# Parts of the output weights made during the attention, and the last head divided inside the output projection

**Trace summary.** One profiled execution on the slowest core, in us unless ns is written; L12 is line 12 of the kernel. 1 busy time (PEld: TensorE's weight loads), 2 busy tenths in 40 slices (PEclk: granted clock), 3 DMA queues, 4 the chain that ended last, 5 costly groups with the idle time before them and its releaser, 6 DMA issues. The chain is left out here.

```text
span 896.2 us, 12251 instructions
## 1 busy us (share of the span) xinstructions
PE 774.5 (86%) x4089; PEld 620.1 (69%) x4089; DVE 491.6 (55%) x890; ACT 331.2 (37%) x706; POOL 361.2 (40%) x363
## 2 busy tenths in 40 slices
PE   4950898878786699986999999996999999999998
PEld 3630676766675478864677767775876888888886
DVE  5880677666575877748456666665335233322233
ACT  3421543333331444434454455552441312333221
POOL 1015677777772122006454555520221233443231
PEclk9985799899899799995999999998998999999999
DMA  8526798988984200001000000003030011100003
GB/s 192 193 69 176 233 325 274 302 276 279 309 248 152 96 0 1 0 0 48 1 2 15 16 17 16 16 16 110 1 86 13 1 48 47 47 14 32 0 1 115
DMA packets 53058, 84.84 MB, mean 95 GB/s; under 512 B 22875, under 2 KB 26971, under 8 KB 53008
## 3 DMA queue, kind: packets, MB, share of 16 engines
q0 software_dynamic: 12512, 41.61, 15.0%
q1 hardware_dynamic: 35102, 38.56, 13.7%
q10 hardware_dynamic: 5394, 4.03, 1.5%
HBM read 72.32 MB, written 11.87 MB: 94 GB/s over the span
## 5 line engine op out<-in xcount | busy, mean ns | idle before, releaser
L1967 DVE SCALAR_TENSOR_TENSOR X<-psum,gates,X 128x512 f32<-128x512 f32 x80 | 60.1, 751 | 146.8 <-PE psum L1999 146.8
L969 PE MATMUL psum<-G,onehot 128*128 128x260 f32 x468 | 117.6, 415 | 11.0 <-DVE G L871 11.0
L154 POOL DMA_INDIRECT G<-source_table,sources x109 | 106.0, 973 | 43.5 <-issue 39.5
L969 PEld LDWEIGHTS psum<-G,onehot 128*128 128x128 f32 x468 | 96.3, 208 | 29.4 <-DVE G L871 13.1
L1886 POOL TENSOR_TENSOR hid_lo<-hid,hid_hi 128x1024 fp32r<-128x1024 f32 (+1 forms) x24 | 48.3, 2029 | 136.5 <-ACT hid_hi L1919 136.5
L1916 ACT ACTIVATE hid<-psum,b_col 128x512 f32<-128x512 f32 (+1 forms) x48 | 29.5, 615 | 149.5 <-PE psum L1986 136.2
L1500 DVE TENSOR_REDUCE part_max<-psum 128x1 f32<-128x512 f32 (+1 forms) x112 | 61.5, 581 | 35.5 <-PE psum L1583 25.0
L1602 PE MATMUL psum<-Qs,K_hi 128*128 128x256 f32 (+3 forms) x176 | 75.6, 433 | 3.0 <-ACT PT L1467 2.7
L1583 PE MATMUL psum<-K_hi,Qs 128*128 128x512 f32 (+2 forms) x144 | 66.0, 517 | 8.5 <-DVE part_max L1500 4.7
L1618 PE MATMUL psum<-w_stage,Vs 128*128 128x512 f32 (+1 forms) x192 | 72.4, 473 | 0.1
L871 DVE TENSOR_TENSOR G<-G 128x512 f32<-128x512 f32 x109 | 68.6, 696 | 0.9 <-ACT G L913 0.9
(11 more groups left out here) (267 smaller groups left out, 1711.3 us busy)
## 6 DMA issues: line engine op xcount, KB each, us to landing
w_stage<-in_L_ffn_W_dram SPq DMA_DIRECT2D x16, 512.0 KB, 4.6
targets_row<-target_table SPq DMA_DIRECT2D x12, 416.0 KB, 11.5
held<-sums SPq DMA_DIRECT2D x13, 260.0 KB
sums<-flush SPq DMA_DIRECT2D x13, 260.0 KB, 3.8
source_table<-row SPq DMA_DIRECT2D x10, 260.0 KB, 2.1
sums<-zeros ACTq DMA_DIRECT2D x1, 2600.0 KB, 9.5
QT<-inverse_row SPq DMA_DIRECT2D x7, 320.0 KB, 3.7
out_dram<-X SPq DMA_DIRECT2D x4, 512.0 KB
```

The costliest lines, as they stand in the source:

```text
L154: nc.gpsimd.indirect_dma_start(G[0:ne, t, :], None, source_table, bass.IndirectOffsetOnAxis(ap=sources[0:ne, n:n + 1], axis=0)).then_inc(g ...
L969: last = nc.tensor.matmul(psN[b][i], onehot[o][0:ne, t, :], G[b][0:ne, t, i * HALF:(i + 1) * HALF], start=(t == 0), stop=(t == nt - 1))
L1967: nc.vector.scalar_tensor_tensor(X[:, t, :], psE[t % NO][:, :], gates[:, t, bass.ds(e, 1)], X[:, t, :], ALU.mult, ALU.add).then_inc(mixed, 1)
```

**Starting point.**

| | before |
|---|---|
| median of three runs | 897.32 us (897.18 to 900.44) |
| profiled execution, its own time | 897.97 us |
| its span | 896.2 us |
| PE busy | 774.5 us (86%) |
| DVE busy | 491.6 us (55%) |
| ACT busy | 331.2 us (37%) |
| PE busy from 612.0 to 620.6 us | 0.98 us of 8.60 |
| granted clock from 612.0 to 620.6 us | 0.85 |
| PE busy from 620.6 to 660.0 us | 37.20 us of 39.40 |
| start of the fourth and fifth product of the projection | 644.68 and 651.82 us |

**Reference program.**

```python
q, k, v = hx @ Wq, hx @ Wk, hx @ Wv          # by head, (8, 1250, 64)
q, k = _l2norm(q) * sqrt(64) * qn_g, _l2norm(k) * sqrt(64) * kn_g
scores = einsum('bhqd,bhkd->bhqk', q, k) * 64 ** -0.5      # causal mask
attn = softmax(scores, axis=-1)
o = einsum('bhqk,bhkd->bhqd', attn, v)
y = o.transpose(0, 2, 1, 3).reshape(b, n, d) @ Wo
gate = softmax(y @ gate_W + gate_b, axis=-1)
hid = gelu(einsum('bnd,edf->bnef', y, W1) + b1)
eo = einsum('bnef,efd->bned', hid, W2) + b2
out = einsum('bned,bne->bnd', eo, gate)
```

**Modification.** In the last slot of the attention ScalarE copies Wo in four pieces of 128x512 to its high part, behind the exponentials of key tiles 1, 3, 5 and 7, and VectorE makes the low part after them. Both lie in two tiles that the projection of the heads, the first set of head buffers and later the second experts' weights share. VectorE divides only the first chunk (512 columns) of the last head in the attention; columns 512 to 1279 are divided from PSUM in the output projection, 256 columns ahead of each of its parts 2 to 4. The projection's own products move to PSUM banks 0 to 4, and TensorE waits for the gate's low weights in the gate's product instead of ahead of the loop.

```diff
@@ -113,12 +113,16 @@
             sum_edges(nc, sem, bank, bases, passes, source_table, window_table, target_table, sums, added, carrier,
                       G, G_ahead, sources, relative, iota_row, gathered, gathered_ahead, stage, (Wv, Wk, Wq),
                       columns, cols_loaded, (ln_g, ln_b, qn_g, kn_g), S, sums_loaded)
+        shared = [sb(f"parts_shared{i}", [P, 2 * NP], F32R) for i in range(2)]
+        Wo_parts = [tile[:, 0:KC * D].rearrange("p (c n) -> p c n", c=KC) for tile in shared]
         with ExitStack() as heads:
             QT, KT = (heads.enter_context(nc.sbuf_tensor(name, [P, KC, NP], F32)) for name in ("QT", "KT"))
             V = heads.enter_context(nc.sbuf_tensor("V", [P, NT, D], F32))
-            project_heads(nc, sem, carrier, bank, X, S, ident, sums, QT, KT, V, stage, columns, sums_loaded,
+            project_heads(nc, sem, carrier, bank, X, S, ident, sums, QT, KT, V, stage, columns, sums_loaded, Wo_parts,
+                          [tile[:, KC * D:KC * D + KC * P].rearrange("p (c n) -> p c n", c=KC) for tile in shared],
                           [room[:, NT * ROW + i * D:NT * ROW + (i + 1) * D] for i in range(3)])
-            attend(nc, sem, psum, ident, QT, KT, V, OT, sum_rows, stage[1:3], sums_row, inverse_row, weights_ahead, wo_loaded, Wo, masks)
+            attend(nc, sem, psum, ident, QT, KT, V, OT, sum_rows, stage[1:3], sums_row, inverse_row, weights_ahead, wo_loaded, Wo, masks,
+                   [tile[:, i * NP:(i + 1) * NP] for tile in shared for i in range(2)], Wo_parts)
 
         F = W1.shape[2]
...
@@ -993,12 +997,12 @@
         rstd = [sb(f"ln_rstd{b}", [P, 1]) for b in range(2)]
         eps = sb("ln_eps", [P, 2])
         g_col, b_col, qn_col, kn_col = columns
-        W_hi = [sb(f"Wqkv_hi{m}", [P, KC, D], F32R) for m in range(3)]
+        W_hi = high_parts + [sb("Wqkv_hi2", [P, KC, D], F32R)]
         W_lo = [sb(f"Wqkv_lo{m}", [P, KC, D], F32R) for m in range(3)]
         Hn = [sb(f"qkv_Hn{b}", [P, D]) for b in range(2)]
         HT = [sb(f"qkv_HT{b}", [P, KC, P]) for b in range(2)]
-        HT_hi = [sb(f"qkv_HT_hi{b}", [P, KC, P], F32R) for b in range(2)]
-        HT_lo = [sb(f"qkv_HT_lo{b}", [P, KC, P], F32R) for b in range(2)]
+        HT_hi = [first_rows[0], sb("qkv_HT_hi1", [P, KC, P], F32R)]
+        HT_lo = [first_rows[1], sb("qkv_HT_lo1", [P, KC, P], F32R)]
         x1 = [sb(f"x1_{b}", [P, D]) for b in range(2)]
         length = [sb(f"length{b}", [P, 2, H]) for b in range(2)]
...
@@ -1297,10 +1302,10 @@
         assert NPC % REGIONS == 0 and NK % 2 == 0
         SLOTS = [(h, c) for h in range(H) for c in range(NC)]
 
-        Q = [sb(f"Qs{b}", [P, NP], F32R) for b in range(2)]
-        K_hi = [sb(f"K_hi{b}", [P, NP], F32R) for b in range(2)]
-        QM = [sb(f"queries_maxima{b}", [P, NP], F32R) for b in range(2)]
-        K_lo = [sb(f"K_lo{b}", [P, NP], F32R) for b in range(2)]
+        Q = [first_set[0], sb("Qs1", [P, NP], F32R)]
+        K_hi = [first_set[1], sb("K_hi1", [P, NP], F32R)]
+        QM = [first_set[2], sb("queries_maxima1", [P, NP], F32R)]
+        K_lo = [first_set[3], sb("K_lo1", [P, NP], F32R)]
         Vs = [sb(f"Vs{b}", [P, NT, P]) for b in range(2)]
         width = [max(len(tiles) for tiles in CHUNKS if k <= tiles[-1]) * P for k in range(NT)]
...
@@ -1351,6 +1358,7 @@
 
         FIRST_COLUMNS = [(0, CQ * P), (CQ * P, NP)]
         RESULT_STEP = [1, 1, 2]
+        WO_STEPS = [1, 3, 5, 7]
         ROW_AFTER = [1, 2, 2]
         TURN_STEP = [1, 3, 1]
         PIECE_STEPS = [(0, 2), (4, 5), (1, 6)]
@@ -1452,6 +1460,12 @@
                     nc.scalar.activation(OT[rows, h // 2, q0:q0 + n], psO[chunk_no(h, c) % 2][rows, 0:n], ACT.Copy)
                     nc.scalar.activation(sum_rows[one, q0:q0 + n], psO[chunk_no(h, c) % 2][one, 0:n], ACT.Copy).then_inc(o_read, 1)
 
+                def high_weights(i):
+                    if i == 0:
+                        act.wait_ge(wo_loaded, 16)
+                        act.wait_ge(keyed, NK * (H - 1))
+                    nc.scalar.activation(Wo_hi[:, i, :], Wo_raw[:, i, :], ACT.Copy).then_inc(wo_hi_ready, 1)
+
                 rows, others = halves(0)
                 for q0, q1 in FIRST_COLUMNS:
                     nc.scalar.activation(Q[0][rows, q0:q1], QT[rows, 0, q0:q1], ACT.Copy).then_inc(first_staged, 1)
@@ -1467,6 +1481,8 @@
                         nc.scalar.activation(PT[s % 2][kt][:, lo:hi], psK[n % 2][:, lo:hi], ACT.Exp).then_inc(weighed, 1)
                         if s >= 2 and kt == RESULT_STEP[c] and SLOTS[s - 2][0] < H - 1:
                             results(*SLOTS[s - 2])
+                        if s == len(SLOTS) - 1 and kt in WO_STEPS:
+                            high_weights(WO_STEPS.index(kt))
 
             @block.vector
             def _(dve):
@@ -1521,16 +1537,18 @@
                     dve.wait_ge(inverse_spread, 16 * (h + 1))
                     nc.vector.tensor_tensor(OT[rows, h // 2, :], OT[rows, h // 2, :], inverse[rows, :], ALU.mult).then_inc(divided, 1)
 
-                def last_results(c):
-                    h, n = H - 1, len(CHUNKS[c]) * P
+                def last_results():
+                    h, n = H - 1, len(CHUNKS[0]) * P
                     rows, others = halves(h)
-                    q0, ps = CHUNKS[c][0] * P, psO[chunk_no(h, c) % 2]
-                    dve.wait_ge(attended, chunk_no(h, c) + 1)
-                    if c > 0:
-                        dve.wait_ge(o_read, chunk_no(h, c))
+                    ps = psO[chunk_no(h, 0) % 2]
+                    dve.wait_ge(attended, chunk_no(h, 0) + 1)
                     nc.vector.reciprocal(last_inverse[rows, 0:n], ps[others, 0:n]).then_inc(last_inverted, 1)
-                    dve.wait_ge(last_inverted, c + 1)
-                    nc.vector.tensor_tensor(OT[rows, h // 2, q0:q0 + n], ps[rows, 0:n], last_inverse[rows, 0:n], ALU.mult).then_inc(o_read, 1)
+                    dve.wait_ge(last_inverted, 1)
+                    nc.vector.tensor_tensor(OT[rows, h // 2, 0:n], ps[rows, 0:n], last_inverse[rows, 0:n], ALU.mult).then_inc(o_read, 1)
+
+                def low_weights(i):
+                    dve.wait_ge(wo_hi_ready, i + 1)
+                    nc.vector.tensor_tensor(Wo_lo[:, i, :], Wo_raw[:, i, :], Wo_hi[:, i, :].bitcast(F32), ALU.subtract)
 
                 rows, others = halves(0)
...
@@ -1557,11 +1575,11 @@
                     if c == 2 and h >= 2:
                         divide(h - 2)
                 divide(H - 3)
-                last_results(0)
+                last_results()
                 invert_sums(H - 2)
+                for i in range(KC):
+                    low_weights(i)
                 divide(H - 2)
-                last_results(1)
-                last_results(2)
 
             @block.tensor
...
@@ -1661,20 +1679,24 @@
 
         STEP = 2 * P
         NS = NP // STEP
-        Wo_hi, Wo_lo = sb("Wo_hi", [P, KC, D], F32R), sb("Wo_lo", [P, KC, D], F32R)
+        Wo_hi, Wo_lo = Wo_parts
+        LAST, SUMS = slice(DH, 2 * DH), slice(0, DH)
+        FIRST_LEFT = 4 * P // STEP
+        results_left = psum[:, 5 * 512:5 * 512 + NP - 4 * P]
+        inverse = sb("last_inverse", [P, STEP])
         OT_hi, OT_lo = sb("OT_hi", [P, KC, NP], F32R), sb("OT_lo", [P, KC, NP], F32R)
         gW = sb("gate_weights", [P, KC, H])
         gW_hi, gW_lo = sb("gate_hi", [P, KC, H], F32R), sb("gate_lo", [P, KC, H], F32R)
         gb_col = sb("gate_bias", [H, 1])
 
         gate_loaded = sem("gate_loaded")
-        wo_hi_ready, wo_lo_ready = sem("wo_hi_ready"), sem("wo_lo_ready")
+        left_inverted, left_divided = sem("left_inverted"), sem("left_divided")
         gate_hi_ready, gate_lo_ready = sem("gate_hi_ready"), sem("gate_lo_ready")
         ot_hi_ready, ot_lo_ready = sem("ot_hi_ready"), sem("ot_lo_ready")
         y_made, y_hi_ready, y_lo_ready = sem("y_made"), sem("y_hi_ready"), sem("y_lo_ready")
         logits_made, logits_read = sem("logits_made"), sem("logits_read")
 
-        psY, psL = bank[2:6], bank[6]
+        psY, psL = bank[0:4], bank[4]
         yT_hi, yT_lo = yT
 
...
             def _(act):
-                act.wait_ge(wo_loaded, 16)
-                nc.scalar.activation(Wo_hi[:, :, :], Wo_raw[:, :, :], ACT.Copy).then_inc(wo_hi_ready, 1)
                 def part(n):
                     cols = bass.ds(n * STEP, STEP)
+                    if not isinstance(n, int):
+                        act.wait_ge(left_divided, n - (FIRST_LEFT - 1))
                     nc.scalar.activation(OT_hi[:, :, cols], OT[:, :, cols], ACT.Copy).then_inc(ot_hi_ready, 1)
 
...
@@ -1737,8 +1759,17 @@
 
             @block.vector
             def _(dve):
+                def divide(n):
+                    left = bass.ds((n - FIRST_LEFT) * STEP, STEP)
+                    nc.vector.reciprocal(inverse[LAST, :], results_left[SUMS, left]).then_inc(left_inverted, 1)
+                    dve.wait_ge(left_inverted, n - (FIRST_LEFT - 1))
```

(36 more changed lines are left out.)

**Predicted.** TensorE was taken to set the time before and after a 7.62 us idle gap. Savings of 6.2 + 2.0 + 1.1 = 9.3 us, less 0.3 us for added copies, gave 888.4 us, 80% range 886.3 to 892.0.

**After the run.** The edit saved 1.0% of the run time.

| | before | after |
|---|---|---|
| median time | 897.25 us (895.98 to 900.44, 6 runs) | 888.26 us (885.76 to 891.08, 6 runs) |
| ratio of the times | | 0.9895, 95% interval 0.9871 to 0.9919 |
| span of the profiled execution | 896.2 us | 886.5 us |
| end of the last value matmul | 612.95 | 612.46 |
| TensorE idle up to the projection's first matmul | 7.63 us | 1.42 us |

A forecast was written before the change was run, and what follows sets the result against it.

The forecast's parts named there:

- idle time of TensorE between the attention and the output projection: Between attention and projection: VectorE's last two chunks and the weight copy leave TensorE's path, saving 6.2 us.
- The first product: Start of the output projection: full clock and no wait for the low weights make it about 2 us shorter.
- The copies in the attention: Last attention slot: four ScalarE copies of about 0.48 us mostly fit between exponentials; 0.3 us charged.
- The step that failed: Output projection's loop: VectorE gains 2.2 us per 7.14 us pass, results have a pass of slack, TensorE should not stall.
- The gate's wait: Output projection: TensorE's 1.42 us wait for the gate's low part moves behind a product, saving 1.1 us.

The follow-up runs named there:

- 16 fillers: The kernel before with 16 further TensorE matmuls of 512 columns, which nothing reads, behind its last value matmul: 898.20 us, ratio 0.9980 to 1.0021.

**Why the prediction was right, and the step that missed.**

The prediction gave 888.4 us (886.3 to 892.0), and the kernel takes 888.26 us instead of 897.25. The parts of the gain are read from one execution of each kernel, over the stretch from the end of the attention's last value matmul to the first matmul of the experts' block: 49.28 us before, 40.56 us after.

**The main cause of the 9.0 us is the idle time of TensorE between the attention and the output projection, 7.63 us before and 1.42 us after: 6.21 of the 8.72 us by which the stretch is shorter.** It was the sum of two pieces of work on other engines: VectorE's last two chunks of head 7, which ended 4.4 us behind TensorE, and ScalarE's copy of the output weights, 1.91 us. The prediction took 6.2 us for both, and 6.21 us are measured. With the weights made ahead but the division left where it was, the idle time is 5.87 us; with the division moved but the weights left, 3.26 us. Each of them, with the gate's wait moved as in the changed kernel, takes about half the gain (893.29 and 892.76 us, beside 898.08 us for the kernel before).

**The first product.** The prediction said 2 us less, from the full clock and from the wait for the low weights that goes; it is 1.99 us less, 6.14 us instead of 8.13. (All products here are counted up to where the next one's matmuls start or could have started; the 8.29 us above hold 0.16 us more, in which the last matmul would have overlapped the next product.) The size was right, and two experiments show the shares. With the kernel before, but TensorE kept busy by matmuls and transposes that nothing reads, the clock stayed at full and the product took 7.36 us: the clock alone gives 0.77 us. With the weights made ahead but the division left in the attention, the clock was at half as the product began, and the product took 7.34 us: the weights alone give at most 0.79 us, as the clock was also back a little sooner, 3.4 us into the product and not 4.2. The two add up to 1.56 of the 1.99 us. At half clock the waits for the low parts were hidden behind slow matmuls; at full clock TensorE reaches them sooner (0.62 us for the low weights) and stands there, so either repair alone gives less than it seems to be worth. The Trainium skill, "TensorE: Matmul & The Clock Gate", section "What's actually happening", has the clock at one of two levels by how busy TensorE has lately been; the traces agree, 0.50 after 7.63 us of idle time and 1.00 after 1.42 us.

**The copies in the attention.** The prediction charged 0.3 us; they cost nothing. They took 0.62 us each, more than the 0.48 us it had. Behind two of them ScalarE still idled 0.19 us before the next exponential, behind the other two not at all; the last slot took 13.14 us, and 13.13 us before.

**The step that failed** is the one on the loop of the output projection: VectorE gains 2.2 us of division per pass, results have a whole pass of slack, "so TensorE should not stall". The rest behind the first product, with the wait of 1.42 us for the gate's low weights taken out, should have been 33.36 - 1.42 = 31.94 us; it is 33.00. TensorE waits 0.87 us ahead of the third product for VectorE's low part of y. The results did have a pass of slack; the low parts of y, which VectorE makes behind them in the same pass, did not. With the weights made ahead but the division left in the attention there was no such wait, and the part behind the first product took 31.85 us. The slack was read from a later pass, and the first pass of the loop differs in two things. GpSimd makes the low part of the first expert's weights in it, and TensorE, now without its wait for the gate, comes to it 1.4 us sooner. The reciprocal and the product delayed VectorE's subtraction into the second of GpSimd's two: that one ran from 624.1 to 626.5 us, VectorE's started at 625.02 and took 2.58 us instead of 1.23, so that it ended at 627.60, 1.09 us behind GpSimd's end. With GpSimd's work held back to 640.12 us and nothing else changed, VectorE's subtraction took 1.23 us, the wait was gone, and the stretch fell from 40.56 to 39.71 us. The Trainium skill, "SBUF — State Buffer", section "Who interferes with whom", says that a VectorE instruction with two inputs in SBUF and a GpSimd instruction that reads SBUF share a port, and that the one that comes second stands still until the first is done; these numbers agree with it.

**The gate's wait.** The prediction took 1.1 us for moving TensorE's wait for the gate's low weights behind a product. The wait was 1.42 us, 1.58 us with that overlap, and is gone, but it had also given VectorE the time that the loop now lacks: with the wait put back in the changed kernel, TensorE's new wait disappeared, and the stretch took 41.13 us instead of 40.56. Net, moving it is worth 0.57 us, not 1.1.

So the sum was 6.2 + 2.0 + 1.1 - 0.3 = 9.0 us, and the stretch shows 6.21 + 1.99 + 1.58 - 1.06 = 8.72 us. The gate's wait was 0.5 us larger than its term and the copies cost 0.3 us less, which made up for most of the 1.06 us that the loop took. That the total is nearer than its terms is luck.

What stays open: with GpSimd's work held back, the 0.85 us did not show in the median (888.32 us), which four runs cannot decide. The profiled execution had the clock at half in the first matmuls of the experts' block; whether the edit brings that was not tried.

**What to carry to other kernels.**

Where one engine's work ends a stage and another's opens the next, add up the tail and the head between TensorE's last and first matmul: both come off one by one, and the work finds room in engines that idle inside the stages. Ask of the slack in a loop whether it is there in the first pass too, where work from before the loop (here GpSimd's subtraction) still runs. A wait that is taken away lets TensorE arrive sooner at the next one; price the two together.

**What the runs showed of the hardware.**

- The granted clock fell to half after idle times shorter than the 7.63 us of the kernel before: with 5.87 us it was at 0.50 as the first product began; with 4.35 us it fell as the product began and was at 0.50 for some 7 of its 9.54 us; with 3.26 us, four matmuls and 0.63 us more it fell in the middle of the product. It did not fall after 1.42 us (three profiled kernels) nor after 1.47 and 0.48 us with 2.16 us of work between.
- How soon the fall came differed too. Before, the clock was still at 1.00 up to 618.0 us, 5.05 us after TensorE's last matmul; with only the weights ahead it fell at about 619.4 us, 2.5 us after TensorE's last matmul. Once, with GpSimd's work held back, it fell at about 654.2 us, 2.2 us after TensorE had resumed behind waits of 0.69 and 1.20 us; in the changed kernel, with waits of 0.69 and 0.90 us at the same place, it did not.
- How long the half clock lasted once TensorE worked again differed: about 4.2 us in the kernel before (620.58 to about 624.8), about 3.4 us with only the weights ahead (622.76 to about 626.2), about 7 us in the one with 16 fillers. Work that only shortens an idle time from 7.6 to 4.4 us brought nothing (898.20 us, beside 898.08 us).
- Two subtractions of GpSimd took 4.76 us together in the changed kernel and 5.76 us before. In both a low part of VectorE ran into them. In the changed kernel they took 2.40 us each, and VectorE's, which started inside the second one, 2.58 us instead of 1.23. Before, VectorE's started at 632.44, inside the first one, and took 1.48 us; GpSimd's first took 2.41 us and its second, from 632.8, 3.40 us. So whichever started second was the late one.
